# Softmax denominators inverted on 128x4 and spread by TensorE, beside an LSTM recurrence

### What is the reference?

```python
def step(carry, xp_t):                       # 1024 steps, one after the other
    prev_h, prev_c = carry
    h_bar = xp_t + prev_h @ Wh
    ...                                      # i, f, o = sigmoid; g = tanh
    next_c = f * prev_c + i * g
    next_h = o * jnp.tanh(next_c)
    return ((next_h, next_c), next_h)
...
attn = jax.nn.softmax(scores, axis=-1)       # causal, over image key and word keys
out = jnp.einsum('bhqk,bhkd->bhqd', attn, v)
out = out.transpose(0, 2, 1, 3).reshape(B, S, EMBED)
out = out @ c_proj_w + c_proj_b
...
x = x + lstm(x);  x = x + attention(x)
```

### What was edited?

Before, one product with `sel` (128x128) copied each slot's denominators to the 32 partitions of the slot, and VectorE took 128x128 reciprocals from PSUM, in two halves in the bodies. Now the product has `oT` as weights and four columns of `sel` as moving data, which gives the denominators as 128 queries x 4 heads; VectorE takes 128x4 reciprocals; four products spread them back to 128x128 in PSUM, with a column of `rec`, repeated 32 times, as weights and the identity as moving data. VectorE's product with `oT` reads them there. One use of `misc` is added to each tile, and `OT_ready` is dropped as `misc_free` says the same.

```diff
-        rec = sb("rec", [P, BLOCK])
+        rec = sb("rec", [P, QUADS])
...
+            def denominators():
+                mm(misc[:, 0:QUADS], oT[:, :], sel[:, ::LANES], start=True, stop=True).then_inc(misc_ready, 1)
+
+            def spread_reciprocals():
+                for j in range(QUADS):
+                    last = mm(misc[quad(j), 0:BLOCK], rec[:, j:j + 1].to_broadcast([P, LANES]), ident[:, :],
+                              start=True, stop=True, tile_position=(0, LANES * j))
+                last.then_inc(misc_ready, 1)
...
                     if st == 10 and old:
                         open_misc("sel")
                         pe.wait_ge(oT_ready, T)
-                        mm(misc[:, 0:BLOCK], sel[:, :], oT[:, :], start=True, stop=True).then_inc(misc_ready, 1)
+                        denominators()
+                    if st == 11 and old:
+                        open_misc("spread")
+                        spread_reciprocals()
                     if st == 14 and old:
                         open_misc("proj")
-                        pe.wait_ge(OT_ready, T)
...
                 open_misc("sel")
                 pe.wait_ge(oT_ready, T + 1)
-                mm(misc[:, 0:BLOCK], sel[:, :], oT[:, :], start=True, stop=True).then_inc(misc_ready, 1)
+                denominators()
+                open_misc("spread")
+                spread_reciprocals()
...
                     if st == 10 and old:
                         dve.wait_ge(misc_ready, misc_use(ph, n, new, old, "sel") + 1)
-                        v.reciprocal(rec[:, 0:BLOCK // 2], misc[:, 0:BLOCK // 2])
-                    if st == 11 and old:
-                        v.reciprocal(rec[:, BLOCK // 2:], misc[:, BLOCK // 2:BLOCK]).then_inc(misc_free, 1)
+                        v.reciprocal(rec[:, :], misc[:, 0:QUADS]).then_inc(misc_free, 1)
                     if st == 12 and old:
-                        dve.wait_ge(misc_free, misc_use(ph, n, new, old, "sel") + 1)
-                        v.tensor_tensor(OT[:, :], oT[:, :], rec[:, :], ALU.mult).then_inc(OT_ready, 1)
+                        dve.wait_ge(misc_ready, misc_use(ph, n, new, old, "spread") + 1)
+                        v.tensor_tensor(OT[:, :], oT[:, :], misc[:, 0:BLOCK], ALU.mult).then_inc(misc_free, 1)
...
                 dve.wait_ge(misc_ready, last_use(n, "sel") + 1)
-                v.reciprocal(rec[:, :], misc[:, 0:BLOCK]).then_inc(misc_free, 1)
-                dve.wait_ge(misc_free, last_use(n, "sel") + 1)
-                v.tensor_tensor(OT[:, :], oT[:, :], rec[:, :], ALU.mult).then_inc(OT_ready, 1)
+                v.reciprocal(rec[:, :], misc[:, 0:QUADS]).then_inc(misc_free, 1)
+                dve.wait_ge(misc_ready, last_use(n, "spread") + 1)
+                v.tensor_tensor(OT[:, :], oT[:, :], misc[:, 0:BLOCK], ALU.mult).then_inc(misc_free, 1)
```

More of the change, by code:

```diff
@@ L162, in lstm_attention @@
                                         for name in ("scores_ready", "scores_t_ready", "exp_done")]
-        max0_done, max_done, mt_done, pv_ready, oT_ready, OT_ready = sems(
-            "max0_done max_done mt_done pv_ready oT_ready OT_ready")
+        max0_done, max_done, mt_done, pv_ready, oT_ready = sems(
+            "max0_done max_done mt_done pv_ready oT_ready")
         g_ready, ifg_done, t_done, th_done, tho_done, c_done, tc_done, h_done = [
@@ L200, in misc_use @@
             first = not inner(n)
-            names = (["q", "k", "img1", "v"] + ["init"] * first + ["max"]) * new + ["sel", "proj"] * old + ["img2"] * new
-            before = 8 * tiles_before(ph, n) + (ph - 1) + inner(n) - 2 * (not (ph == 1 and first))
+            names = (["q", "k", "img1", "v"] + ["init"] * first + ["max"]) * new + ["sel", "spread", "proj"] * old + ["img2"] * new
+            before = 9 * tiles_before(ph, n) + (ph - 1) + inner(n) - 3 * (not (ph == 1 and first))
             return before + names.index(name)
@@ L227, in lstm_attention @@
         BEFORE = BODIES * (PHASES - 1)
-        USES_BEFORE = 8 * BEFORE + PHASES - 1
+        USES_BEFORE = 9 * BEFORE + PHASES - 1
         def lead(n):
@@ L238, in last_use @@
             names = (["img2"] + ["q"] * (not end) + ["proj"] * (not first) + ["k", "img1", "v", "max"] * (not end)
-                     + ["sel"] + ["end"] * end)
-            return USES_BEFORE + 6 + (0 if first else 8 * n - 1) + names.index(name)
+                     + ["sel", "spread"] + ["end"] * end)
+            return USES_BEFORE + 6 + (0 if first else 9 * n - 1) + names.index(name)
         def last_bodies(body):
@@ L781, in p2, with output_product @@
                     scores_t(c * CHUNK, j, PHASES)
-                def output_product(name, tile, count):
+                def output_product(name, tile):
                     open_misc(name)
-                    pe.wait_ge(OT_ready, count)
                     mm(misc[:, 0:D], OT[:, :], Wp[:, tile % TILES, :], start=True, stop=True).then_inc(misc_ready, 1)
@@ L813, in last_body @@
                 if before:
-                    output_product("proj", n - 1, T)
+                    output_product("proj", n - 1)
                 if start:
@@ L847, in last_body @@
                 pe.wait_ge(oT_ready, T + 1)
-                mm(misc[:, 0:BLOCK], sel[:, :], oT[:, :], start=True, stop=True).then_inc(misc_ready, 1)
+                denominators()
+                open_misc("spread")
+                spread_reciprocals()
                 if not start:
-                    output_product("end", n, T + 1)
+                    output_product("end", n)
             last_bodies(last_body)
```

### What does the profiler show before the change?

How to read it: one execution, slowest core, us unless ns; L and a number is a source line. 1 busy time by engine, 2 the same in 40 slices (tenths; PEclk the granted TensorE clock), 3 DMA queues, 4 the chain that set the end, 5 groups by cost and what they waited for, 6 DMA issues and landing times.

```text
span 2602.3 us, 140986 instructions
## 1 busy us (share of the span) xinstructions
PE 2366.1 (91%) x57464; PEld 1699.5 (65%) x57464; DVE 1939.7 (75%) x15711; ACT 1312.4 (50%) x6979; POOL 289.3 (11%) x527
## 2 busy tenths in 40 slices
PE   4787889999999999999999999999999999999898
PEld 2444466666666666666677666766776677677666
DVE  4777767777777777777777778887778778778343
ACT  1444435555555555555555555555555555555232
POOL 3455530000000000000000000000000000000110
PEclk8999999999999999999999999999999999999899
DMA  4211110000100011011110111111111111111111
GB/s 154 62 52 50 53 54 26 21 26 22 34 30 29 27 32 34 29 34 32 40 33 31 38 39 37 36 41 38 49 36 42 39 48 40 43 43 41 61 68 61
DMA packets 79225, 111.12 MB, mean 43 GB/s; under 512 B 8718, under 2 KB 45966, under 8 KB 78195
## 3 DMA queue, kind: packets, MB, share of 16 engines
q1 hardware_dynamic: 78580, 102.11, 11.7%
HBM read 21.07 MB, written 15.47 MB: 14 GB/s over the span
## 4 chain that ended last, share of the span: by engine, by line
PE 66%; DVE 24%; ACT 4%; issue 4%; DMA 1%; POOL 1%; SPq 0%; DVEq 0%; POOLq 0%
PE gates_ps L479 35%; PE scores_ps L520 12%; DVE gates_t L1036 11%; DVE products L1042 5%; ACT tanh_c L885 3%; PE scores_ps L508 3%; DVE q_head L1129 2%; PE misc_ps L637 2%; DVE h_ring L1060 2%; DVE mx L1028 2%; ACT gates L878 2%; PE misc_ps L638 1%; PE misc_ps L655 1%; PE misc_ps L698 1%; PE pv_ps L586 1%
## 5 line engine op out<-in xcount | busy, mean ns | idle before, releaser
L878 ACT ACTIVATE gates<-gates_t 128x6 f32<-128x6 f32 (+1 forms) x4096 | 733.1, 205 | 1048.6 <-DVE gates_t L1036 1025.6
L479 PE MATMUL gates_ps<-Wh,h_ring 128*2 128x128 f32 (+1 forms) x40960 | 1112.9, 252 | 37.3 <-DVE h_ring L1060 31.0
L1036 DVE STREAM_TRANSPOSE gates_t<-gates_ps 128x96 f32<-128x96 f32 (+1 forms) x4096 | 833.2, 236 | 348.2 <-PE gates_ps L479 331.4
L479 PEld LDWEIGHTS gates_ps<-Wh,h_ring 128*2 128x2 f32 x40960 | 773.1, 84 | 165.1 <-DVE h_ring L1060 68.5
L1042 DVE CUSTOM_DVE_ANT_1 products<-gates 128x4 f32<-128x4 f32 x4096 | 547.0, 171 | 3.2
L1060 DVE SCALAR_TENSOR_TENSOR h_ring<-gates,tanh_c 128x2 f32<-128x2 f32 x2048 | 365.5, 179 | 163.8 <-ACT tanh_c L885 146.3
L885 ACT ACTIVATE tanh_c<-gates 128x2 f32<-128x2 f32 x2048 | 418.7, 204 | 56.2 <-DVE gates L1042 44.2
L479 PE MATMUL gates_ps<-xp_st,pick_rows 128*2 128x128 bf16 x8200 | 294.4, 218 | 139.2 <-DVE gates_t L1036 107.7
L520 PE MATMUL scores_ps<-q_head,kst 128*128 128x128 f32 x2304 | 355.7, 291 | 19.7 <-DVE q_head L1129 18.4
L520 PEld LDWEIGHTS scores_ps<-q_head,kst 128*128 128x128 f32 x2304 | 289.7, 192 | 97.2 <-issue 58.4
L1042 DVE DVE_READ_ACCUMULATOR2_ANT gates<- 128x1 f32 x4096 | 336.8, 82 | 0.0
(11 more groups left out here) (141 smaller groups left out, 1802.8 us busy)
## 6 DMA issues: line engine op xcount, KB each, us to landing
wst<-Wqk SPq DMA_DIRECT2D x65, 256.0 KB, 2.4
gate_inputs<-xp_parts SPq DMA_DIRECT2D x51, 256.0 KB
xp_st<-gate_inputs SPq DMA_DIRECT2D x130, 96.0 KB, 2.0
x1st<-x SPq DMA_DIRECT2D x64, 128.0 KB, 2.2
kst<-kv_all SPq DMA_DIRECT2D x24, 256.0 KB, 2.3
vst<-kv_all SPq DMA_DIRECT2D x8, 512.0 KB, 2.9
kv_all<-kst SPq DMA_DIRECT2D x56, 64.0 KB, 1.8
vst<-kv_all SPq DMA_DIRECT2D x8, 448.0 KB, 3.2
```

The source lines that it names most:

```text
L479: last = mm(gp[b][LANES * j:LANES * j + BATCH, lo:hi], lhsT, rhs[:, at + lo:at + hi], start=start, stop=stop, skip_group_check=True, tile_ ...
L878: nc.scalar.activation(G[b][:, now, :, lo:hi].rearrange("p r g -> p g r"), Tsb[b][:, :].rearrange("p (g r) -> p g r", g=GATES)[:, lo:hi, 0 ...
L1036: v.transpose(Tsb[b][:, cols], gp[b][:, cols]).then_inc(done[b], 1)
```

### What were the times without the change?

| | before |
|---|---|
| time, median of 3 runs (2601.2 to 2612.48) | 2602.4 us |
| profiled execution, its own time | 2604.09 us |
| profiled execution, span | 2602.3 us |
| PE busy | 2366.1 us (91%) |
| PE weight loads busy | 1699.5 us (65%) |
| DVE busy | 1939.7 us (75%) |
| ACT busy | 1312.4 us (50%) |
| chain that ended last | PE 66%, DVE 24%, ACT 4%, issue 4% |
| mean granted TensorE clock | 0.986 |

### Did it help?

Slower: a run takes 0.52% more time than it did.

| | before | after |
|---|---|---|
| median time, runs of both on one chip | 2607.06 us (2601.2 to 2612.48, 6 runs) | 2617.38 us (2614.34 to 2629.2, 6 runs) |
| ratio | | 1.0052, 95% interval 1.0029 to 1.0074 |
| profiled execution, its own time | 2604.09 us | 2616.8 us |
| profiled execution, span | 2602.3 us | 2615.0 us |

A forecast was written before the change was run, and what follows sets the result against it. TensorE was taken to set the pace in the recurrence, with VectorE's reciprocals hidden. Terms 10 + 1 - 2 + 3 = +12 us, shaded to +10 for overlap, gave 2612 us, 2600 to 2624 in 8 of 10 cases.

The forecast's parts named there:

- VectorE's 0.9 us a tile is worth nothing: Recurrence, steps 10 to 12: two reciprocals of 0.55 us a tile were hidden under gate products; removing them gains nearly nothing.
- The spread costs 0.25 us where the scores fill the step: Step 11, between scores and injection: eight added matmul records cost 0.25 to 0.31 us; 40 tiles pay 0.25, +10 us.
- Three blocks pay the same, two half, one nothing: Spread in step 11: three or more key blocks pay 0.25 us, two fit perhaps half (+1 us), one hides it.
- The denominators' product, with four columns instead of 128, returns 0.05 us: Denominators' product on TensorE: both full weight loads stay, so only some 0.05 us returns on about 48 tiles, -2 us.
- +10 + 1 - 2 = +9: Recurrence terms: spread with three or more blocks +10, with two +1, the denominators' narrower product -2 us.
- In the last tiles TensorE waits and spreads, 0.7 us a tile, and a wait of 2.4 us in all goes: +3 us: Last eight tiles: 8 x 0.7 us for reciprocal wait and spread, less 2.4 us image scores waited, about +3.
- 2 us were taken off for overlap between spread and injection: Final adjustment to the sum: +12 us shaded to +10 for overlap between spread and injection.

### Why was the prediction right?

The change made the kernel slower by a factor of 1.0052 (1.0029 to 1.0074), to 2617.4 us; 2612 us was forecast, 10 us over the 2602 us known then, with 2600 to 2624 as the range. Of the chances, the largest, 0.58, went to a change within 0.5%, and the ratio lies on that border with an interval to both sides. The main cause is TensorE work on the path that sets the end: eight more matmul records in each tile and, in the last eight tiles, a wait of TensorE for the reciprocal between its two products. With the new form beside the recurrence alone the ratio was 1.0026 (1.0014 to 1.0037), with it in the last tiles alone 1.0039 (1.0024 to 1.0055). Below, the spread is the four products that copy the reciprocals back to 128 partitions; a step is one time step of the recurrence, and its injection is the product that opens the next step's gates. Point by point:

- *VectorE's 0.9 us a tile is worth nothing, as it lies under the gate products.* Held. VectorE's busy time fell by 51.0 us, and its idle time ahead of the gate transposes, nearly all of it for the gate products, rose by 50.7. With two unused reciprocals put back on VectorE in each tile the ratio was 1.0065 (1.0046 to 1.0084), in one range with the kernel after, and the steps concerned had the same lengths.
- *The spread costs 0.25 us where the scores fill the step.* Held in size for four to seven key blocks: step 12 was 0.24 to 0.25 us longer in 27 of 32 tiles and 0.21 to 0.34 in the others, with the spread between scores and injection. The P·V products have the same shape; their mean busy time, 39 ns a record, gives 0.31 us for eight and was a little too high. The 0.25 us that went into the sum, the lower end of the forecast's 0.25 to 0.31, came without its working. In the last tiles of the kernel before, 32 such records took 1.01 us (2516.76 to 2517.77), which is 0.25 us for eight. The Trainium skill (TensorEngine Tiling (Array Packing), Key Properties) says that different tiles of the array can load weights and multiply at the same time; the trace agrees, as eight records of 284 ns each took about 0.24 us of TensorE's order, where eight full-array records of the scores, also of 128 columns, took 1.09 us (1540.71 to 1541.80).
- *Three blocks pay the same, two half, one nothing.* Missed in all three. It was 0.16, 0 and 0.24 us. With one block the kernel has an unused full-array matmul behind the spread in step 11. In the trace the spread pushes it back, and the next injection comes straight behind it instead of when the transposes are done; with two blocks there is no such matmul, and the spread fits in. I had not counted it. That it is the cause is read from the trace; a run without that matmul wasn't made.
- *The denominators' product, with four columns instead of 128, returns 0.05 us.* Mis-sized: step 11 was 0.10 us shorter with four to seven blocks and as long as before (within 0.01 us) with fewer. In sum the recurrence pays an estimated 7.8 us where +10 + 1 - 2 = +9 was forecast.
- *In the last tiles TensorE waits and spreads, 0.7 us a tile, and a wait of 2.4 us in all goes: +3 us.* Held in sum, but not in each term. The 0.7 us was put in without its working; the next tile's scores begin 0.69 us later (1.02 instead of 0.33 us behind the denominators' product). The 2.4 us was the idle time of the weight loads; the matmuls behind them had waited 1.1 us in all, so less came back. What made up for it was that seven stretches pay and not eight, and that the end behind the last reciprocal is 0.46 us shorter. With four unused matmuls put into the 1.27 us for which TensorE waits for the next tile's queries, in both kernels, the clock stayed at 1.00 and each tile took 21.64 instead of 21.07 us; the seven stretches and the shorter end make 3.5 us.
- *2 us were taken off for overlap between spread and injection.* Not seen: with four to seven blocks step 12 lost the 0.24 to 0.25 us of the spread in full.
- *What the sum left out* was the clock. In the last tiles TensorE stands still for 1.27 us for the next queries, before and after. After the change a four-column product, a wait of 0.27 us and the small spread follow it, and in the profiled run the granted clock fell to 0.93 in three of six tiles (a mean over the tile of the levels 1.2 and 2.4 GHz); each then took 23.2 us instead of 21.6. Filling the short wait with a matmul left this as it was, in four of six tiles. Filling the long one with four matmuls held the clock at 1.00 in all, and the ratio was 1.0042 (1.0028 to 1.0056). The lower clock is therefore not the spread's alone: with the long wait filled, the same spread ran at 1.00. Whether the same four matmuls elsewhere in the tile would have done it too wasn't tried. Nor is it the new form's alone, as with the old form in the last tiles one profile showed 0.94 in a tile and another 1.00 in all. The page TensorE: Matmul & The Clock Gate of the Trainium skill says (Part 1) that "the default state is throttled, and activity releases the throttle"; that agrees with the runs in which the wait was filled.

What the clock is worth in the mean over runs isn't settled. In the profile it is some 6.4 us (1.6 us in each of three tiles and in the last stretch). Between the 1.0042 with the long wait filled and the 1.0052 to 1.0067 of the kernel after and its two variants (a matmul in the short wait, unused reciprocals on VectorE) it would be 3 to 6 us, with intervals that overlap. The mean granted clock of all runs was 0.987 to 0.988 in the kernel before, 0.986 in the kernel after and 0.9885 in it with the long wait filled, but it also holds the falls that come inside the recurrence, in kernels of either form. By the terms without the clock the change costs 11.3 us, where 12 us had been added up. The 2 us taken off and the clock left out both lower the forecast; that 10 us lies so near the 10.3 us by the medians is in part luck, as the ratio of the same runs gives 13.6 us.

### What carries over to other kernels?

Ask of each engine that gets work what it was doing at that place: 51 us of VectorE were free because TensorE was late there, and a quarter of a microsecond of TensorE was not. A product of TensorE that needs another engine's answer to a product just before it puts a wait into TensorE's order, 0.27 us here; place useful work between the two (no run here did: the one matmul tried there was unused). Where TensorE stands still in every turn of a loop, look at the granted clock behind that wait: here it was 1.27 us, the clock fell more often once thin work stood behind it, and four unused matmuls in it, which left 0.38 us of it, went with a clock of 1.00 in all tiles of the profile.

### What did the runs show that was not expected?

- The tile with the least work paid like the fullest: with one key block, where an unused matmul stands behind the spread, step 12 was 0.24 us longer, and with two blocks, where none stands there, 0 us.
- A four-column fp32 product gave 0.10 us back against one of 128 columns, though both load two full sets of weights, but only in the phases with four key blocks and more; with fewer, step 11 kept its length.
- TensorE's granted clock fell (0.93 over the tile) although the longest wait was 1.27 us and TensorE was busy for 21.09 of 23.20 us, and filling 0.27 us right behind that wait didn't help, while filling about 0.9 us of the wait itself did.
